# Reordering the head of a soft mixture, and starting two attentions on half of the batches

## The edit

The second mixture's head: TensorE makes four logits products before the first transpose instead of three. ScalarE makes three sets of exponentials before its first copy of a transpose and takes the rest in another order; VectorE takes its copies, shares and low halves in another order. The last down products of the first mixture, and the combining product of the second, run one half of the batches to the end and then the other. VectorE adds, norms and hands on each half by itself, with a power on GpSimd for each. The attention's transposes, queries and remainders for the second half of the batches move into the first unit, and the spreading product of that half into the second one, with two copies of double width on ScalarE between the first unit's exponentials. Some of TensorE's filling products (`warm`) go.

```diff
 # GpSimd, attention
-                rstd(v, "at")
+                for h in range(2):
+                    pool.wait_ge(sem["at_mv"], v("at_mv", 3 * h + 3))
+                    pool.tensor_tensor(ARS[:, 2 * h:2 * h + 2], AVE[:, 2 * h:2 * h + 2], EXPO[:, 0:2], ALU.pow).then_inc(sem["at_rs"], 1)
...
 # ScalarE, attention
+                queries(0)
                 for k in range(0, NK, 2):
                     after("qx_ps", k + 1)
                     copy(QE[:, k, 0:2 * N], bank(2 + k, 0, 2 * N), "at_qe")
-                for k in range(NK):
-                    after("qx_ps", NK + k + 1)
-                    copy(QE[:, k, 2 * N:4 * N], bank(2 + k, 2 * N, 4 * N), "at_qe")
...
-                after("xb")
                 maxima(0)
+                queries(1)
                 for u in range(UNITS):
...
                     act.activation(ET[u % 2][0:S2].rearrange("p (a h) n -> p a (h n)", a=2), src, ACT.Exp,
                                    scale=float(HD) ** -0.5).then_inc(sem["at_exp"], 1)
+                    if u == 0:
+                        for k in range(0, NK, 2):
+                            after("qx_ps", NK + k + 2)
+                            copy(QE[:, k:k + 2, 2 * N:4 * N], bank(4 + k // 2).rearrange("p (k n) -> p k n", k=2), "at_qe")
...
 # ScalarE, second mixture
-                exps(0)
-                exps(1)
-                for k in range(8):
-                    if k + 2 < 8:
-                        exps(k + 2)
-                    if k % 2 == 0:
-                        turned_even(k)
-                    if k >= 1:
+                for k in range(3):
+                    exps(k)
+                for k in range(0, 4, 2):
+                    turned_even(k)
+                    if k:
                         slots_high(k - 1)
-                slots_high(7)
+                    exps(k + 3)
+                    slots_high(k)
+                    exps(k + 4)
+                turned_even(4)
+                slots_high(3)
+                exps(7)
+                slots_high(4)
+                turned_even(6)
+                for k in range(5, 8):
+                    slots_high(k)
...
 # VectorE
+            def begin(v, done, h):
+
+                for b in (2 * h, 2 * h + 1):
+                    dve.wait_ge(sem[done], b + 1)
+                    last = dve.bn_stats(AST[:, b, :], X[:, b, :])
+                last.then_inc(sem["at_mv"], 1)
+
+            def spreads(v, h):
+
+                dve.wait_ge(sem["at_mv"], v("at_mv", 3 * h + 1))
+                dve.memset(PASS[:, 2:3], 0.0)
+                for b in (2 * h, 2 * h + 1):
+                    last = dve.bn_aggr(AMV[:, b, :], AST[:, b, :])
+                last.then_inc(sem["at_mv"], 1)
+                dve.wait_ge(sem["at_mv"], v("at_mv", 3 * h + 2))
+                dve.tensor_scalar(AVE[:, 2 * h:2 * h + 2], AMV[:, 2 * h:2 * h + 2, 1], LN_EPS, None, ALU.add).then_inc(sem["at_mv"], 1)
+
+            def normed(v, h):
+
+                dve.wait_ge(sem["at_rs"], v("at_rs", h + 1))
+                for b in (2 * h, 2 * h + 1):
+                    dve.tensor_scalar(AN[:, b, :], X[:, b, :], AMV[:, b, 0:1], ARS[:, b:b + 1], ALU.subtract,
+                                      ALU.mult).then_inc(sem["at_xn"], 1)
...
                     if b == 0:
+                        remainders(1)
                         highest(1, 0)
...
 # VectorE, end of the first mixture
-                                for b in (2 * h, 2 * h + 1):
-                                    after("done", b + 1)
-                                    last = dve.bn_stats(AST[:, b, :], x[:, b, :])
-                            last.then_inc(sem["at_mv"], 1)
+                                begin(turn("a2"), "m1_done", h)
+                                if h == 0:
+                                    spreads(turn("a2"), 0)
+                            normed(turn("a2"), 0)
+                            spreads(turn("a2"), 1)
+                            low_piece(last_pieces()[1])
+                            normed(turn("a2"), 1)
...
 # VectorE, second mixture's head
                     largest(k)
                     kept(k)
+                    if k in (4, 6):
+                        turned_odd(k - 3)
+                    if k in (5, 7):
+                        slots_low(k - 5)
                     if k:
                         shares(k - 1)
-                    if k >= 3 and (k - 3) % 2 == 1:
-                        turned_odd(k - 3)
-                    if k >= 4:
-                        slots_low(k - 4)
+                    if k == 6:
+                        slots_low(1)
+                turned_odd(5)
                 shares(7)
+                slots_low(3)
                 larger(1)
-                turned_odd(5)
...
 # VectorE, second mixture's end
-                after("cm_ps", 8)
                 for h in range(2):
...
+                    after("cm_ps", h + 1)
...
+                    begin(turn("a3"), "m2_done", h)
+                    spreads(turn("a3"), h)
+                    normed(turn("a3"), h)
...
 # TensorE, attention
-                warm(1 if stage == "a2" else 4, 14)
-                for h in range(2):
...
+                warm(1 if stage == "a2" else 4, 8 if stage == "a2" else 0)
...
+                normed(0)
+                warm(4, 1)
+                queries(0)
+                pe.wait_ge(sem["m1_done" if stage == "a2" else "m2_done"], NB)
...
                 scores(0, 0)
-                spread(1)
                 scores(0, 1)
                 for u in range(UNITS):
                     b, r = divmod(u, 2)
...
+                    if u == 1:
+                        spread(1)
                     turned_scores(u)
                     if r == 0:
                         maxima(b)
                     if u == 0:
-                        after("qe", NK // 2 + NK)
-                        warm(4, 4)
+                        normed(1)
+                        queries(1)
                     if u >= 3:
                         outputs(u - 3)
                     less_maxima(u)
...
 # TensorE, second mixture
-                for k in range(3):
+                for k in range(4):
                     logits(k)
-                for k in range(5):
+                for k in range(4):
                     turn_exps(k)
                     if k:
                         slots(k - 1)
-                    logits(k + 3)
+                    logits(k + 4)
+                turn_exps(4)
+                slots(3)
...
-                for k in range(8):
-                    after("ctt", k + 1)
-                    after("es", k + 1)
-                    after("one", k + 1)
-                    for b in range(NB):
...
+                for h in range(2):
+                    for k in range(8):
+                        if h == 0:
+                            after("ctt", k + 1)
+                            after("es", k + 1)
+                            after("one", k + 1)
+                        for b in range(2):
...
```

More of the change, by code:

```diff
@@ L644, in after, with queries @@
                     act.wait_ge(sem["at_" + name], v("at_" + name, k))
-                for h in range(2):
+                def queries(h):
                     after("xn_ps", h + 1)
-                    copy(ANT[:, 2 * h:2 * h + 2, :], half4((0, 6)[h]), "at_xnt")
-                for h in range(2):
+                    copy(ANT[:, 2 * h:2 * h + 2, :], half4((0, 4)[h]), "at_xnt")
                     after("q_ps", h + 1)
-                    act.activation(QHL[:, 0, 2 * N * h:2 * N * h + 2 * N], bank((1, 7)[h], 0, 2 * N), ACT.Identity,
+                    act.activation(QHL[:, 0, 2 * N * h:2 * N * h + 2 * N], bank((1, 5)[h], 0, 2 * N), ACT.Identity,
                                    bias=0.0 if stage == "a2" else vec("bq3")).then_inc(sem["at_qh"], 1)
+                queries(0)
                 for k in range(0, NK, 2):
@@ L1055, in a1, with attention @@
                 last.then_inc(sem["a1_done"], 1)
-            def attention(stage, prev):
+            def attention(stage):
                 v = turn(stage)
@@ L1062, in after, with remainders @@
                     dve.wait_ge(sem["at_" + name], v("at_" + name, k))
[L1064 to L1071, removed]
+                def remainders(h):
                     after("qh", h + 1)
@@ L1223, in m1 @@
                             for h in range(2):
-                                after("dn_ps", 4 * e + 4 + h)
+                                after("dn_ps", 4 * e + 1 + h)
                                 for b in (2 * h, 2 * h + 1):
@@ L1327, in m2 @@
                         dve.tensor_tensor(CTT[:, k, :, :], bank4(2), CTT[:, k, :, :], ALU.add).then_inc(sem["m2_lm"], 1)
-                after("cm_ps", 8)
                 for h in range(2):
-                    last = dve.reciprocal(NR2[:, 2 * h:2 * h + 2], PS[:, 2 + h, 0:2 * (D + 1)].rearrange("p (b n) -> p b n", b=2)[:, :, D])
-                step(last)
-                for b in range(NB):
```

(63 more changed lines are left out.)

15 lines of the change are left out of this document (8 added, 7 removed).

## The computation

```python
# x: 32 batches x 128 rows x 128; ctx_1024: 120 rows per batch
...
# step 4, first mixture ("m1"): 8 experts, the best two gates per row
out = relu(normed @ W1[e] + b1[e]) @ W2[e] + b2[e] + xf ; y = sum_e cw[e] * out[e]
# step 5, second attention ("a2"): 16 heads of 8, mask
x = x + softmax(where(mask == 0, -1e20, q @ k.T) / sqrt(8)) @ v @ Wo.T + bo   # q from layernorm(x)
# step 6, second mixture ("m2"): 16 experts of 64 slots each
logits = layernorm(x) @ se                       # 128 rows x 1024 slots
dispatch = softmax(logits, axis=rows); combine = softmax(logits, axis=slots)
slots = x.T @ dispatch
eout = (gelu(slots @ Wg + bg) * (slots @ Wu + bu)) @ Wd + bd
x = x + combine @ eout
# step 7, third attention ("a3"): 16 heads of 8, no mask
x = x + softmax(q @ k.T * 8 ** -0.5) @ v @ Wo + bo                            # q from layernorm(x)
# step 8, third mixture ("m3"): the nearest centroid's expert
...
```

## Baseline

| | |
|---|---|
| time, median of 3 runs | 346.76 us (345.5 to 347.05) |
| the profiled execution's own time | 346.35 us |
| its span on the slowest core | 344.5 us |
| TensorE, VectorE, ScalarE, GpSimd busy | 82%, 64%, 52%, 36% of the span |
| chain that ended last | TensorE 61%, VectorE 21%, ScalarE 6%, GpSimd 5% |
| last down products of the first mixture | 125.71 to 130.34 us |
| first scores of the second attention | 138.78 us |
| first logits of the second mixture | 178.32 us |
| combining product of the second mixture | 254.20 to 261.62 us |
| first scores of the third attention | 270.61 us |

### One profiled run, no edit

How to read it: one execution, slowest core, us unless ns; L and a number is a source line. 1 busy time by engine, 2 the same in 40 slices (tenths; PEclk the granted TensorE clock), 3 DMA queues, 4 the chain that set the end, 5 groups by cost and what they waited for, 6 DMA issues and landing times.

```text
span 344.5 us, 6774 instructions; the slowest of 8 cores (339.8 to 344.5 us)
## 1 busy us (share of the span) xinstructions
PE 283.7 (82%) x2662; PEld 199.5 (58%) x2662; DVE 221.4 (64%) x562; ACT 178.6 (52%) x362; POOL 123.1 (36%) x135
## 2 busy tenths in 40 slices
PE   1768498779999998889786577899988779799993
PEld 1545146346888884446633466678885468556663
DVE  2597864474778665656645757767824664667996
ACT  2221231825888873457417655375680489245652
POOL 3326194064000003066233330645521168136563
PEclk9987879999999999999678988699999955589999
DMA  8994000023066630000000000000000000000000
GB/s 167 310 328 152 1 0 1 2 91 156 17 229 244 229 139 0 2 2 3 3 0 0 0 2 0 0 3 5 2 2 0 2 2 2 3 0 1 2 2 30
DMA packets 3590, 18.38 MB, mean 53 GB/s; under 512 B 823, under 2 KB 1119, under 8 KB 2023
## 3 DMA queue, kind: packets, MB, share of 16 engines
q1 hardware_dynamic: 3415, 17.71, 15.7%
q10 hardware_dynamic: 144, 0.25, 0.2%
HBM read 17.69 MB, written 0.26 MB: 52 GB/s over the span
## 4 chain that ended last, share of the span: by engine, by line
PE 61%; DVE 21%; ACT 6%; POOL 5%; issue 4%; DMA 2%; SPq 0%; DVEq 0%; ACTq 0%; POOLq 0%
PE PS L1807 8%; PE PS L1893 3%; PE PS L1427 3%; DMA ROW<-in_rows 2%; DVE MA L1097 2%; PE PS L1857 2%; PE PS L1940 2%; PE PS L1431 2%; PE PS L1956 2%; PE PS L1798 2%; PE PS L1408 2%; PE PS L1952 2%; PE PS L1953 2%; PE PS L1794 2%; PE PS L1795 2%
## 5 line engine op out<-in xcount | busy, mean ns | idle before, releaser
L399 POOL TENSOR_TENSOR ARS<-AVE,EXPO 128x4 f32<-128x4 f32 x8 | 8.5, 1064 | 76.9 <-DVE AVE L870 76.9
L495 POOL TENSOR_TENSOR MA<-MA 120x1024 f16<-120x1024 f32 x12 | 26.2, 2188 | 26.8 <-ACT MA L687 26.8
L1807 PEld LDWEIGHTS PS<-W,MA 128*128 128x128 f32 x256 | 33.0, 192 | 4.0
L1807 PE MATMUL PS<-W,MA 128*128 128x128 f32 x256 | 33.1, 275 | 0.0
L710 ACT ACTIVATE MA<-PS,B1P 128x512 f32<-128x512 f32 x32 | 21.8, 681 | 8.4 <-PE PS L1807 5.0
L1097 DVE TENSOR_REDUCE MA<-PS 128x4 f32<-128x480 f32 x32 | 19.5, 652 | 9.9 <-PE PS L1660 9.8
L539 POOL TENSOR_TENSOR MA<-MA 128x512 f16<-128x512 f32 x16 | 18.6, 1161 | 16.4 <-ACT MA L827 16.4
L1427 PE MATMUL PS<-SELX 128*128 128x512 f16 x78 | 23.2, 438 | 1.3 <-ACT SET L637 1.3
L550 ACT ACTIVATE ANT<-PS 128x256 f32<-128x256 f32 (+2 forms) x15 | 6.4, 426 | 31.1 <-PE PS L1617 13.8
L681 ACT ACTIVATE MA<-PS 120x1024 f32<-120x1024 f32 x16 | 16.4, 1024 | 7.0 <-PE PS L1694 6.0
L687 ACT ACTIVATE MA<-PS 120x1024 f16<-120x1024 f32 x16 | 16.3, 1017 | 0.0
(11 more groups left out here) (368 smaller groups left out, 886.8 us busy)
## 6 DMA issues: line engine op xcount, KB each, us to landing
AA<-in_split SPq DMA_DIRECT2D x9, 1024.0 KB, 5.1
W<-in_w SPq DMA_DIRECT2D x2, 2048.0 KB, 19.2
MA<-in_mid SPq DMA_DIRECT2D x1, 1216.0 KB, 11.4
ROW<-in_rows SPq DMA_DIRECT2D x1, 512.0 KB, 8.1
SELX<-in_select SPq DMA_DIRECT2D x1, 512.0 KB, 17.8
EAR<-in_early SPq DMA_DIRECT2D x1, 384.0 KB, 5.7
X<-in_x SPq DMA_DIRECT2D x1, 256.0 KB, 3.4
LAT<-in_late SPq DMA_DIRECT2D x1, 256.0 KB, 16.8
```

The lines of the kernel that those rows point to most:

```text
L495: pool.tensor_tensor(ETL[u % 3][0:S2], ET[u % 2][0:S2], ETH[u % 3][0:S2], ALU.subtract).then_inc(sem["at_etl"], 1)
L1807: last = mm(bank(k, N * b, N * b + N), HID[:, c, N * b:N * b + N], W2[:, e - 1, c, :], start=(c == 0 and b in ((0, 2) if e == E1 else (0,) ...
```

## Measured

The edit saved 0.74% of the run time.

The changed kernel takes 344.35 us (median of 20 runs) against 346.72 us before, a ratio of 0.9926 with a 95% interval of 0.9905 to 0.9947: about 2.4 us faster. The times are medians over all runs, while the ratios leave out the runs in which cores were held up at a lower granted clock (without these the medians are up to 0.9 us lower).

A forecast was written before the change was run, and what follows sets the result against it. In the second mixture's head no engine was taken as full, each waiting in turn on the others; GpSimd's subtractions paced the third attention. Sum: 346.8 - 5 + 1.5 = 343.3 us, range 340.0 to 346.6.

The forecast's parts named there:

- The head of the second mixture: Second mixture's head: one more logits product in front and exponentials one step further ahead gain about 5 us.
- The second attention: Second attention's start: first exponential about 1.3 us earlier, second about 1.6 us later; TensorE's order carries a 1.5 us loss.
- The third attention: Third attention: first scores 2.8 us earlier, insertion costs about as much, GpSimd's subtractions then set the pace; nothing counted.

## Review

### Why the prediction was right, and where it was not

The time was forecast at 343.3 us, and 344.35 us was measured, against 346.72 us before; the direction and the range held. The three terms under it were each too small or missing, and the time came out near the forecast because their errors cancel, which is luck.

**The head of the second mixture (forecast 5 us gained): right mechanism of waits, too small, and half of the reason was wrong.** The forecast said that no engine is full there, that ScalarE and TensorE wait for VectorE in turn, and that a further logits product in front, together with exponentials taken a step further ahead, would bring the last slots product 5 us earlier. The head went from 33.3 to 26.0 us, 7.3 us. The main cause of the measured gain is TensorE's order alone, which issues every logits product one step earlier: with it changed and nothing else, the kernel took 339.65 us, and with the three new orders of the head and unchanged attentions 339.83 us, which is the same within the intervals. Both stood beside 346.64 us for the kernel before, so the head is worth 7 us and the rest of the change loses 4.5 us of it (344.35 - 339.83). VectorE's wait for logits went from 12.7 to 2.9 us on one core. The other half, the new orders of ScalarE and VectorE, had been given a share; alone they made the kernel slower, 350.20 us against 346.97. The forecast had read the waits of ScalarE and TensorE for VectorE, and not the wait of VectorE itself for TensorE, which closes the ring.

**The second attention (forecast 1.5 us lost): right sign, a missing term.** The forecast said that the first exponential would come 1.3 us earlier and the second unit's 1.6 us later, since the spreading product, two copies and the turned scores now follow each other between them. The first came 2.5 us earlier, the second unit's 2.2 us later, and the stage lost 3.8 us. The order alone, at the full clock, puts 2.7 us more between the first and second unit: that was the forecast's 2.9 (1.3 + 1.6). What makes the turned scores wait for the copies the forecast did not say. By the kernel's text the second unit reads none of the second half's values; it waits because its turned scores are written to the two banks that the copies empty. What the forecast left out is TensorE's clock. In the changed kernel TensorE was granted half of its clock for some 10 us from about the first exponential on, and products in the chain took up to 1.75 times as long (a pair of mask products 0.98 us instead of 0.56). With filling products put into the waits and nothing else changed, the clock stayed at 1.00, the stage took 50.1 instead of 53.7 us, and the kernel 339.16 us. With the second half's products back ahead of the first unit and four filling products back in it, the clock stayed at 1.00 too. Which of the two holds it there was not separated; the six filling products that are missing ahead of the attention's transposes do not make it fall by themselves, as they are missing in that kernel too.

**The third attention (forecast no change): a balance that held only at the full clock.** The forecast held that the earlier start and the insertion would cancel, since GpSimd's subtractions set the pace from the second unit on. The first scores did come earlier, by 3.2 us counted from the last exponential table load (19.3 us before, 16.1 after; forecast 2.8). GpSimd's first subtraction needs the first unit's second exponential, which stands behind the two copies. It came 28.1 us after the table load instead of 26.2, and from there to the stage's end both kernels took some 25.4 us, so GpSimd's pace held as forecast. With the filling products the clock fell later, the first subtraction came after 26.2 us, as before, and the stage took 50.6 us: at the full clock the earlier start and the insertion do cancel. In the changed kernel the clock had fallen ahead of the first exponential, and that is the missing term again. Its size is not sure. The stage went from 51.7 to 53.5 us in the medians, a loss of 1.8 us, but with the same unchanged attention behind the new head alone it took 52.9 us, which leaves 0.6 us. With the second half's work ahead of the first unit again it took 49.9 us.

**The sum.** 7.3 us gained in the head, 3.8 and 1.8 us lost in the attentions and 0.2 us lost in the experts leave 1.5 us, as the medians of the spans over the cores say (342.1 to 340.7 us), beside 2.4 us in the timed runs. The head was undersized by 2.3 us and the losses by 4.1 us, so the nearness of 343.3 to 344.35 owes much to errors that cancel. That the joints as built are a loss is shown by themselves: without the new head the kernel took 351.36 us, 4.4 us more than before. That it is the insertion into the first units, with the lower clock that came with it, and not the halves, is shown by moving the second half's work ahead of the first unit again: 333.57 us, 10.8 us below the whole change. How the second attention's loss splits is shown by the filling products: 2.7 us for the order and 3.4 us for the clock, less the 2.5 us that the first exponential came earlier, make 3.6 of the 3.8 us.

### What to carry to other kernels

Where engines with fixed orders wait for each other in turn, look for the engine whose own wait closes the ring, and issue its input one step earlier; the orders of the others may be worth nothing, or cost, without that. Work that moves out of a start does not vanish: put between two units that follow each other, a product and its copies become a chain with the next unit, even if each engine in it is idle for part of the time, and even if that unit only needs the banks that they hold. Here that cost 2.7 us in one attention and 2.8 us in the other, at the full clock. When products leave a stretch in which TensorE waits much, read the granted clock there, and fill the waits if it falls.

### What the runs showed of the hardware

The granted clock fell without any long idle piece of TensorE. On one core of the changed kernel TensorE was busy for 2.81 and 3.31 of 4 us (132 to 140 us), and in the next 4 us, of which it was busy for 2.51, the granted clock fell from 1.00 to 0.50 (2.4 to 1.2 GHz; 0.58 on average in that stretch), to come back after about 10 us. No wait of TensorE in this attention was longer than 1.70 us, on any core. The same stretches with filling products, busy for 3.96 and 3.83 of 4 us from 136 to 144 us, kept 1.00. The Trainium skill, "TensorE: Matmul & The Clock Gate", section "Part 1: The HAM clock gate", states that the gate has two rates and that recent activity of the engine selects between them. The stretches that lie wholly in one level agree, with 1.00 and 0.50; 0.58 and 0.64 are stretches that hold a change.

What the fall costs depends on what waits for TensorE. In the second attention about 10 us at the lower clock cost 3.4 us. In the third the clock was 0.50 for 24 us on one core of the kernel before too (278 to 302 us), while GpSimd's subtractions followed each other in steps of 2.2 to 2.5 us in the medians, before as after.

The power on GpSimd shrinks by less than a third when its size is halved. On one core it took 1.00 to 1.04 us for 128x4 elements before, and 0.70 to 0.71 us for 128x2 after; one of each took about 0.36 us more. So two halves cost more than the whole.
